# 64-row matmuls of the attention put in one run, and the clip of the scores moved from before to after the exponential

### Which function is being tuned?

```python
s = jnp.clip(hs @ Ws1.T @ Ws2.T + bs2, -CLAMP, CLAMP)      # CLAMP = 32, 16 heads x 64 slots
es, enz = jnp.exp(s), jnp.exp(-cumlogsumexp(s, axis=2))
A = tril(q @ k.T * scale)
ok = enz * (A @ es)
qv = softmax(ok)
W2 = tril((qv * enz) @ es.T)
o = W2 @ v                                                   # then norm, gate, Wo
h = silu(gate(x)) * up(x);  ffn = h @ down.T                 # INTER = 688 = 5 * 128 + 48
```

### What does the change do?

Four things. The product of the carried state (`pT` with `s_v`, 64 rows) moves from behind `wm @ v` to right behind the other 64-row product (`esT` with `pT`); for this, o goes to the upper half of its banks. The state update `es.T @ v` follows `wm @ v` directly. The scores are exponentiated by ScalarE straight from PSUM, VectorE's clip ahead of it is gone, and GpSimd bounds the result by exp(-32) and exp(32); TensorE waits for that. The last chunk of the down projection takes 128 rows, padded with zeros, where it took 48.

```diff
+ES_MIN, ES_MAX = float(np.exp(np.float32(-CLAMP))), float(np.exp(np.float32(CLAMP)))
...
 # TensorE
-                    unit(pe, c_es, i, g)
+                    unit(pe, g_es, i, g)
...
-                        r = P if c < KI - 1 else LAST
-                        ins = mm(bank[:, 2, 0:D], f_th[0:r, c, :], w_down[0:r, c, :], False, False)
+                        ins = mm(bank[:, 2, 0:D], f_th[:, c, :], w_down[:, c, :], False, False)
...
                     for h in range(GH):
                         lo, q = (h % 2) * M, h // 2
-                        ins = mm(bank[:, 6 - h % 2, q * P:(q + 1) * P], esT[lo:lo + M, p1 % 2, q * P:(q + 1) * P], pT[lo:lo + M, q * P:(q + 1) * P], True, True)
+                        mm(bank[:, 6 - h % 2, q * P:(q + 1) * P], esT[lo:lo + M, p1 % 2, q * P:(q + 1) * P], pT[lo:lo + M, q * P:(q + 1) * P], True, True)
+
+                    unit(pe, v_s2, i, g - 1 - GROUPS)
+                    if g == 1:
+                        reached(pe, reset_v, i, 1, 1)
+                    if now:
+                        unit(pe, v_sg, i, g)
+                    for h in range(GH):
+                        lo, q = (h % 2) * M, h // 2
+                        ins = mm(bank[:, 6 + h % 2, 256 + q * P:256 + (q + 1) * P], pT[lo:lo + M, q * P:(q + 1) * P], s_v[lo:lo + M, 2 * p1 + q, :], q == 0, False)
                     ins.then_inc(p_w2, 1)
...
                     for h in range(GH):
                         q, w = h // 2, slot(h) * P
-                        mm(bank[:, 6 + h % 2, q * P:(q + 1) * P], wm[:, w:w + P], v_sb[:, p1 % 2, h * P:(h + 1) * P], q == 0, False)
+                        ins = mm(bank[:, 6 + h % 2, 256 + q * P:256 + (q + 1) * P], wm[:, w:w + P], v_sb[:, p1 % 2, h * P:(h + 1) * P], False, q == 1)
+                    ins.then_inc(p_o, 1)
+                if prv:
+
                     for h in range(GH):
                         lo, q = (h % 2) * M, h // 2
-                        ins = mm(bank[:, 6 + h % 2, q * P:(q + 1) * P], pT[lo:lo + M, q * P:(q + 1) * P], s_v[lo:lo + M, 2 * p1 + q, :], False, q == 1)
-                    ins.then_inc(p_o, 1)
+                        ins = mm(bank[lo:lo + M, 5, q * P:(q + 1) * P], es[:, p1 % 2, h * M:(h + 1) * M], v_sb[:, p1 % 2, h * P:(h + 1) * P], True, True)
+                    ins.then_inc(p_s2, 1)
...
 # ScalarE
-                    unit(act, v_sc, i, g + 1)
-                    act.activation(es[:, (g + 1) % 2, :], es[:, (g + 1) % 2, :], ACT.Exp, scale=exp_scale).then_inc(c_es, 1)
+                    unit(act, p_s, i, g + 1)
+                    unit(act, p_s2, i, g - 1)
+                    act.activation(es[:, (g + 1) % 2, :], bank[:, 3, 0:256], ACT.Exp, scale=exp_scale).then_inc(c_es, 1)
...
 # VectorE
-                    ts(es[:, (g + 1) % 2, :], bank[:, 3, 0:256], clip_lo, clip_hi, ALU.max, ALU.min).then_inc(v_sc, 1)
...
 # GpSimd, behind rope and ahead of the gate product and of pr
+                if nxt:
+                    unit(pool, c_es, i, g + 1)
+                    apart(pool)
+                    x = es[:, (g + 1) % 2, :]
+                    ts(x, x, ES_MIN, ES_MAX, ALU.max, ALU.min).then_inc(g_es, 1)
```

More of the change, by code:

```diff
@@ L219, in build @@
         wo_scale, sum_down, sum_up = (scales[:, 20 + n:21 + n] for n in range(3))
-        s_scale, s_bias, clip_hi, clip_lo, exp_scale = (scales[:, 23 + n:24 + n] for n in range(5))
+        s_scale, s_bias, exp_scale = (scales[:, 23 + n:24 + n] for n in range(3))
         ws2_raw = s_v[:, :, :].rearrange("p h n -> p (h n)")
@@ L343, in build @@
         p_s = sem("p_s")
-        v_sc = sem("v_sc")
+        g_es = sem("g_es")
         c_es = sem("c_es")
@@ L380, in build @@
         v_f = sem("v_f")
+        v_fpad = sem("v_fpad")
         st_out = sem("st_out")
@@ L809, in step @@
                     mm(bank[:, 3, 0:256], s_f16[:], ws2[:, n1 * 256:(n1 + 1) * 256], True, True).then_inc(p_s, 1)
[L810 to L815, removed]
                 if nxt:
@@ L824, in step @@
                     project(bank[:, 4, :], 2, n1).then_inc(p_v, 1)
-                    if g == 0 and tile2:
-                        unit(pe, v_s2, i, g - 1)
-                        l0_xnT(i + 2)
                     if g == -1:
@@ L832, in step @@
                     project(bank[:, 7, :], 3, n1).then_inc(p_g, 1)
+                    if g == 0 and tile2:
+                        unit(pe, v_s2, i, g - 1)
+                        l0_xnT(i + 2)
                 if g == 1:
@@ L843, in step @@
                     if tile1:
-                        unit(pe, v_sc, i, g + 1)
+                        unit(pe, c_es, i, g + 1)
                         l0_out(i + 1)
@@ L1025, in wo_high @@
                     copy(wo_f16[:, 2 * n:2 * n + 2, 0, :], tmp).then_inc(c_wo, 1)
-            act.wait_ge(v_scale, 18)
+            act.wait_ge(v_scale, 15)
             act.activation(ws2_raw, ws2_raw, ACT.Copy, scale=w_scales[:, 3:4]).then_inc(c_ws2, 1)
@@ L1067, in step @@
                 if g == 0 and now:
+                    if isinstance(i, int) and i == 0:
+                        act.wait_ge(v_fpad, 1)
                     reached(act, p_gate, i, 1, 1)
@@ L1097, in step @@
                     unit(act, c_o, i, g - 2, 5, 5)
-                    copy(o_sb, bank[:, 6:8, 0:256]).then_inc(c_o, 1)
+                    copy(o_sb, bank[:, 6:8, 256:512]).then_inc(c_o, 1)
                 if nxt:
-                    unit(act, v_sc, i, g + 1)
-                    act.activation(es[:, (g + 1) % 2, :], es[:, (g + 1) % 2, :], ACT.Exp, scale=exp_scale).then_inc(c_es, 1)
+                    unit(act, p_s, i, g + 1)
+                    unit(act, p_s2, i, g - 1)
+                    act.activation(es[:, (g + 1) % 2, :], bank[:, 3, 0:256], ACT.Exp, scale=exp_scale).then_inc(c_es, 1)
                     unit(act, p_v, i, g + 1)
@@ L1391, in _ @@
                     tt(s_bias, s_bias, s_scale, ALU.mult).then_inc(v_scale, 1)
[L1392 to L1396, removed]
             one_hot(*range(LUT + N_TOP - 1, LUT + TOP0_AT))
@@ L1513, in next_rope @@
                         s_low(0)
+                        dve.memset(f_th[:, KI - 1, :], 0.0).then_inc(v_fpad, 1)
                     if g in (3, -1):
```

### Where does the old version spend its time?

One profiled execution on the slowest core, in us unless ns is written; L12 is line 12 of the kernel. 1 busy time (PEld: TensorE's weight loads), 2 busy tenths in 40 slices (PEclk: granted clock), 3 DMA queues, 4 the chain that ended last, 5 costly groups with the idle time before them and its releaser, 6 DMA issues.

```text
span 1442.2 us, 30402 instructions
## 1 busy us (share of the span) xinstructions
PE 1353.0 (94%) x10380; PEld 983.5 (68%) x10380; DVE 1263.2 (88%) x1906; ACT 651.0 (45%) x1916; POOL 733.2 (51%) x840
## 2 busy tenths in 40 slices
PE   4776589999999999999999999999999999999996
PEld 2332267777777777777777777777777777777775
DVE  7898998989898989999998999899999989897542
ACT  4366644444434444444444444444444444444452
POOL 4004745564645556465556464554646455646454
PEclk9899799999999999999999999999999999999998
DMA  9160000000000000000000000000000000000000
GB/s 319 70 208 0 8 1 9 1 12 1 11 0 4 7 4 7 4 7 0 11 0 11 0 11 0 4 7 4 7 4 7 0 11 0 7 1 5 2 5 4
DMA packets 20915, 27.87 MB, mean 19 GB/s; under 512 B 2854, under 2 KB 18906, under 8 KB 19852
## 3 DMA queue, kind: packets, MB, share of 16 engines
q1 hardware_dynamic: 20876, 27.36, 5.7%
HBM read 23.16 MB, written 4.19 MB: 19 GB/s over the span
## 4 chain that ended last, share of the span: by engine, by line
PE 68%; DVE 16%; issue 7%; POOL 6%; ACT 1%; DMA 1%; DVEq 0%; POOLq 0%; SPq 0%; ACTq 0%
PE bank L512 59%; PE bank L666 3%; DVE zbuf L1147 2%; DVE top L1150 2%; DVE zbuf L1158 2%; DVE arena L1441 2%; PE bank L771 2%; DVE norm L1179 1%; PE bank L535 1%; PE bank L685 1%; DVE arena L1265 1%; PE bank L690 1%; POOL arena L1724 1%; POOL w_f L1649 1%; POOL norm L1618 1%
## 5 line engine op out<-in xcount | busy, mean ns | idle before, releaser
L865 ACT ACTIVATE arena<-bank 128x512 f32<-128x512 f32 (+3 forms) x400 | 230.6, 610 | 391.4 <-PE bank L771 302.3
L512 PE MATMUL bank<-arena 128*128 128x128 f32 (+3 forms) x3072 | 395.6, 284 | 0.7 <-ACT arena L865 0.2
L512 PE MATMUL bank<-w_f,x_f 128*128 128x512 f16 x1536 | 357.8, 381 | 4.8 <-POOL w_f L1649 3.1
L512 PEld LDWEIGHTS bank<-arena 128*128 128x128 f32 (+2 forms) x3072 | 327.6, 182 | 42.5 <-issue 20.9
L1150 DVE MAX8 top<-zbuf 128x8 f32<-128x1024 f32 x208 | 254.0, 1221 | 10.0 <-DVE zbuf L1147 2.8
L512 PEld LDWEIGHTS bank<-w_f,x_f 128*128 128x128 f16 x1536 | 143.1, 99 | 169.6 <-issue 12.6
L1147 DVE MATCH_REPLACE8 zbuf<-top,zbuf 128x1024 f32<-128x1024 f32 x192 | 232.1, 1209 | 0.2
L1712 POOL TENSOR_TENSOR arena<-arena 128x512 f32<-128x512 f32 x64 | 81.6, 1275 | 237.9 <-DVE arena L1441 237.3
L1694 POOL TENSOR_SCALAR small<-small 128x4 f32<-128x4 f32 x64 | 12.4, 194 | 258.2 <-ACT arena L1065 258.2
L1483 DVE RECIPROCAL arena<-csum 128x256 f32<-128x256 f32 x64 | 111.3, 1739 | 0.0
L1091 ACT ACTIVATE arena<-arena,small 128x64 f32<-128x64 f32 x256 | 85.5, 336 | 37.8 <-DVE small L1531 37.8
(11 more groups left out here) (237 smaller groups left out, 2428.9 us busy)
## 6 DMA issues: line engine op xcount, KB each, us to landing
wo<-in_u SPq DMA_DIRECT2D x4, 512.0 KB, 5.7
x_in<-in_u SPq DMA_DIRECT2D x16, 128.0 KB, 2.0
w_f<-in_wqT SPq DMA_DIRECT2D x2, 1024.0 KB, 5.8
w_f<-in_wvT SPq DMA_DIRECT2D x2, 1024.0 KB, 9.9
arena<-in_wkT SPq DMA_DIRECT2D x2, 1024.0 KB, 4.9
xy_scratch<-wo SPq DMA_DIRECT2D x4, 512.0 KB, 10.8
wo<-in_woT SPq DMA_DIRECT2D x1, 2048.0 KB, 8.2
xy_in<-xy_scratch SPq DMA_DIRECT2D x16, 128.0 KB, 2.0
```

Of the source, the lines that this page charges most:

```text
L512: return pe.matmul(o, lhsT, rhs, start=start, stop=stop)
L865: return act.activation(o, i_, ACT.Copy, scale=scale)
```

### How long did it take before?

| | before |
|---|---|
| device time, median of 3 (range) | 1444.48 us (1444.18 to 1445.15) |
| profiled execution: time, span | 1444.01 us, 1442.2 us |
| TensorE busy | 1353.0 us, 94% |
| VectorE busy | 1263.2 us, 88% |
| ScalarE busy | 651.0 us, 45% |
| GpSimd busy | 733.2 us, 51% |
| granted TensorE clock, mean | 0.982 |

### What happened to the run time?

Change in run time: +3.2%.

| | before | after |
|---|---|---|
| device time, median (range) | 1444.67 us (1444.18 to 1445.15), 4 runs | 1489.49 us (1487.59 to 1491.31), 4 runs |
| ratio, 95% interval | | 1.0315 (1.0303 to 1.0327) |
| profiled execution: time, span | 1444.01, 1442.2 us | 1491.31, 1489.3 us |
| granted TensorE clock, mean | 0.982 | 0.982 |

The account below looks back on a forecast made before the run. TensorE, busy almost without a gap, was taken to bound the kernel unless another engine held it. Its steps summed to 0.66 us more a tile, about 10 us over 15 tiles, less 2 us: 1451 us, between 1431 and 1461.

Parts of the forecast that it names:

- The direction: Whole kernel: slower with chance 0.52, within 0.2% with 0.10, faster by over 0.2% with 0.38.
- The price of the bound: GpSimd, in front of pr: the bound was estimated at 0.42 us, from a cast of twice the elements at 0.61 us.
- four terms: TensorE's four steps in a tile: 0.30 and 0.82 us later in two, gains of 0.17 and 0.29 us in two.
- The slack at pr: Between pr's end and its transposes on TensorE: 0.58 and 0.06 us, against 0.88 us more on the chain.
- The step from group 1 to 2: One of two steps with more slack at pr; TensorE was taken to gain 0.29 us there.
- TensorE's own saving: TensorE's sequence: 0.28 us a step plus the down chunk, 1.3 us a tile, 20 us in all if nothing waits.
- The padded down chunk: Last chunk of the down projection on TensorE: padding it was to save 0.2 us a tile.
- VectorE's clip is off this path: VectorE's clip of the scores was claimed to lie off TensorE's path; no saving was counted for its removal.
- The state product ahead of p_qk: TensorE: the state product now ahead of p_qk delays p_qk by 0.46 us, on the chain over rope to pr.
- The other side: Cheap bound or earlier VectorE: TensorE keeps two thirds of its saving, 1431 us; faster by over 0.2% had chance 0.38.

### Why was the prediction right and wrong?

The forecast was 1451 us (1431 to 1461), more likely slower than faster; the kernel took 1489.49 us. The direction and one mechanism held, the size did not.

Here a step is the time in which TensorE works on one group of four heads; a tile has four, named by the groups they lead from and to, and their lengths are read between the transposes of pr (the softmax's result times `enz`, GpSimd's last product for a group). A steady tile took 78.00 us before and 81.30 us after.

**Main cause.** GpSimd's bound of the exponentials takes 1.08 us in three steps of four and 1.50 us in the fourth, 64 times in all, and it stands in chains that TensorE ends up waiting for. With this operation left out and TensorE released by the exponential itself the kernel took 1422.83 us, 66.7 us less, and each steady step became 1.03 to 1.31 us shorter. Two gains stand against it. With VectorE's clip and no bound, and the new order of matmuls, the kernel took 1442.33 us: so the absence of the clip was worth 19.5 us, and the new order 2.4 us against the 1444.76 us of the kernel before. 66.7 less 19.5 and 2.4 is 44.8 us, the measured loss. Added alone to the kernel before, the new handling of the scores took 1488.14 us.

**The price of the bound: the term that failed.** I took 0.42 us, from a cast of twice the elements that takes 0.61 us. A plain copy of the very tile in that slot takes 0.40 us (0.86 us in the step from 1 to 2), and with it the kernel took 1442.40 us. But maximum and minimum by constants take 1.08 us, and one minimum alone 0.86 us: the kind of operation made the difference, and the row of a cast says nothing about a clip. The 0.68 us between the copy and the clip is worth 47 us, more than the whole loss of 44.8 us. With 1.08 us in my own sum its four terms become +1.48, +0.96, +0.49 and -0.29 us, 2.64 us a tile and about 1482 us in all by estimate, outside the range: this term makes 30 of the 38 us by which the forecast was off. (The terms as I wrote them add up to 1452.5 us, not 1451.)

**The direction: partly luck.** With a copy of nearly the price that I had assumed, the kernel was 2.4 us faster than before and not 7 us slower. The slower outcome that I favoured came from a price that I had not seen.

**The slack at pr: right in mechanism.** I had said that GpSimd's chain to pr has 0.58 and 0.06 us of slack in the steps from 3 to 0 and from 2 to 3 and would hold TensorE there. It does: in the profile after, matmuls of TensorE wait 53.2 us at the transposes of pr. With the bound at its real length the step from 0 to 1, with 1.05 us, is held too: from 2 to 3, 3 to 0 and 0 to 1 the steps grew by 1.29, 0.79 and 0.24 us where I had said +0.82, +0.30 and -0.17.

**The step from group 1 to 2: missed.** I had it gain 0.29 us, as pr has some 5 us of slack in it; it lost 0.98 us. The bound delays the gate product too, this delays ScalarE's tanh, which writes the buffer that this product reads, this delays VectorE's gate, and in this step alone TensorE needs PSUM bank 7, which that gate reads, before the step is over, for the second half of the first layer's scores. I had looked at only one consumer of what stands behind the bound on GpSimd. With the bound moved behind pr, TensorE's wait at bank 7 fell from 16.0 to 2.2 us and this step came back from 21.80 to 20.36 us (20.82 before the change), though the kernel as a whole took 1526.21 us, as TensorE's running sum then waited for the bound.

**TensorE's own saving: right in size, wrong in worth.** I had estimated 0.28 us a step for the merged 64-row run, and it measured 0.29 us (0.20 in the run, 0.09 behind the scores). The padded down chunk gave 0.29 us a tile where I had said 0.2: its twelve matmuls took 2.59 us to the next instruction's start, 747.63 to 750.22, against 2.88 us, 726.20 to 729.08. But it is hardly seen in the time: with the old clip put back and the new order kept the kernel took 1442.33 us, 2.4 us less than before, and a steady tile was no shorter. Other engines then hold TensorE.

**"VectorE's clip is off this path": missed.** I had put its removal at nothing. With the new order of matmuls and no bound the kernel is 19.5 us faster without the clip than with it. In the step from 3 to 0 VectorE's rope starts 0.31 us earlier and the step is 0.31 us shorter; in the step from 1 to 2, 0.72 us shorter, VectorE's mask of the first layer takes 1.29 us and not 2.32. I had named this only as a way to the other side.

**The state product ahead of p_qk: right in one step, nothing in the other.** I had charged 0.46 us for it on the chain to pr. With the old clip and the new order, the step from 3 to 0 bears it out: pr comes 0.45 us later behind the transposes that open the step, the distance from pr to its own transposes falls from 0.58 to 0.14 us, and the step keeps its length, 19.29 us against 19.28, so TensorE's saving goes there. In the step from 2 to 3, where the slack was least, the projection does start 0.44 us later (2.65 us behind the transposes of pr, 768.24 to 770.89; 2.21 us before, 768.13 to 770.34), yet the step takes 16.32 us against 16.35. GpSimd's half of rope does not start there on rope: it starts when GpSimd has finished the output's split and a norm's statistics, 8.29 us behind the transposes before (776.42) and 8.27 us in that kernel (776.51). And VectorE's normalisation, on which the next products of GpSimd wait, ended 0.15 us behind GpSimd's second rope product in both, 779.07 and 779.16 us, though it started at 777.90 in one and 778.45 in the other. The delay fell into time that was idle already.

**The other side.** I had given the faster outcome a condition, a cheap bound or an earlier VectorE, and 1431 us. With a copy of 0.40 us in the bound's place the kernel took 1442 us; without any operation there, and so with the scores unbounded, 1423 us.

### What carries over to other kernels?

Before an operation is moved to another engine, find a row of that operation, with its arithmetic, on that engine; here an estimate from a row of another kind was short by 2.6 times. Then list every wait that stands behind its new place in that engine's order, not only the next one: an engine that is busy half of the time can have no free slot at the point where it is needed. Price what the operation gives back on the engine that it leaves in the same way: here it was 19.5 us. And when one engine is busy 94% of the time and its own work is made shorter, read the slacks of the others first, since they take the gain.

### What did the runs show of the hardware?

On GpSimd, over 128x256 f32 and where VectorE's mask (below) did not run, a maximum and a minimum took 1.08 us, a minimum alone 0.86 us, a copy 0.40 us, and a product or sum of two such tiles 0.73 us. The Trainium skill calls GpSimd's one-input operations roughly line-rate ("GPSIMD Engine Reference", 4.1 Engine selection). For the copy that may do; the clip, with one input too, is slower than the product of two inputs, so here the measurement decides.

VectorE's mask (f32, with `zbuf` as both of its tensor inputs) and GpSimd's products hold each other up. Started while GpSimd was idle the mask took 1.28 to 1.29 us. Started just behind a product of 1.28 us it took 2.32 us, and GpSimd's next product took 1.73 us in place of 0.74. Where the mask came first, as without the bound, it took 1.29 us and GpSimd's product, 1.27 us elsewhere, 2.18 us:

```profile
750.26 1.29 DVE L1162 SCALAR_TENSOR_TENSOR zbuf<-zbuf,thr 128x1024 f32<-128x1024 f32 x1
```

```profile
750.49 2.18 POOL L1719 TENSOR_TENSOR arena<-arena 128x512 f32<-128x512 f32 x1 [1.68 <-ACT arena L866]
```

Both are from the kernel without the bound, the timelines of VectorE and of GpSimd. Whoever comes second is held until about the other's end. The Trainium skill says that GpSimd's SBUF interfaces are shared with VectorE, with contention for VectorE instructions that read two SBUF inputs ("GPSIMD Engine Reference", 1. Specifications); the durations agree. It also fits the bound's 1.50 us in the step from 1 to 2. In the changed kernel's timelines of VectorE and GpSimd the mask stands ahead of the bound and ends at 782.64 us, 0.57 us behind the bound's start:

```profile
781.36 1.28 DVE L1163 SCALAR_TENSOR_TENSOR zbuf<-zbuf,thr 128x1024 f32<-128x1024 f32 x1
```

```profile
782.07 1.50 POOL L1716 TENSOR_SCALAR arena<-arena 128x256 f32<-128x256 f32 x1 [2.09 <-ACT arena L1107]
```

With only the scores changed the bound started 0.14 us behind the mask and took 2.06 us; moved behind pr, away from the mask, it took 1.07 us in this step.
